# Edge layer: one of two joins of product parts moved from VectorE to GpSimd

## The chip, the cores and the metric

The kernel runs on one core of a Trainium2 chip. The metric is the device time of one execution in microseconds (us). The engines are TensorE (PE, with its weight loads as PEld), VectorE (DVE), ScalarE (ACT), GpSimd (POOL) and SyncE (SP); each works through its own list of instructions in order and waits on semaphores for the others.

## The reference, cut to what matters

The program is a graph network of two layers over 12,500 nodes and 212,500 edges: an attention layer, a layernorm, an edge layer, a second layernorm. The change lies in the edge layer. For every edge it computes, from the 32 features of both end nodes and the direction of the edge:

```python
w  = mlp(emb, fc1_w1, fc1_w2)      # 512 weights of the first product, for each edge
s_t, v_t = first product of (s1, v1, direction) with w
w2 = mlp(emb, fc2_w1, fc2_w2)      # 384 weights of the second product, for each edge
vdot2 = einsum('euk,ek->eu', v_t, sh1) / SQRT3
scal  = a2 * (einsum('eu,euw->ew', s_t, Ass) + einsum('eu,euw->ew', vdot2, Avv))
gates = a2 * (einsum('eu,euw->ew', s_t, Bss) + einsum('eu,euw->ew', vdot2, Bvv))
vecs  = a2 * (einsum('eu,euw->ew', s_t, Csv)[:, :, None] * sh1[:, None, :] + einsum('euk,euw->ewk', v_t, Cvs))
edge_out = concatenate([tanh(scal), (vecs * tanh(gates)[:, :, None]).reshape(E, 24)]) * norm[:, None]
return segment_sum(edge_out, edge_dst, num_nodes)
```

The sum of the `s_t` part and the `vdot2` part in `scal` and `gates` is what the changed instruction adds up.

## The kernel before, in words

Edges stand 128 to a tile and 8 tiles to a block (`T = 8`); there are 208 blocks (`NB`). The engines' lists are loops over blocks, four blocks to one turn of the loop (`RING = 4`), with the first and last blocks written out. In block step `i` an engine works on several blocks at once, at different stages.

TensorE computes the weights of each edge tile into PSUM (`p_w`, `tile_weights`), a pair of tiles at a time, for the first product (net 0, "A") of block `i` and for the second product (net 1, "B") of block `i - 1`. VectorE multiplies them by the edge's values out of PSUM into SBUF: `multiply_a` (L1339, L1345) into `prod`, `multiply_b` (L1393, L1397, L1399) into `prodb`, each four times a block. `prodb` holds, for each edge and each of 8 inputs, 64 values: columns 0 to 47 are the products, and columns 48 to 63 (`OB:QB`) are the second part of columns 0 to 15. `join_b` (L1324) adds columns 48 to 63 onto 0 to 15, for half a block (4 tiles, 128 x 512 elements) at a time: `h = 0` when the third `multiply_b` of the step is out, `h = 1` at the end of the step. TensorE then sums the 8 inputs of each half with matmuls against the identity (`sum_b`, L1121) in the next step.

In order, VectorE's step is: `multiply_a` four times with the middle steps of block `i - 1` between them (`one` L1359 and `two` L1362 after the second, `three` L1367, `four` L1372 and `five` L1377 later), `multiply_b` four times with the message steps of block `i - 2` between them (`one` L1410, `two` L1415, `three` L1422), `vdot_sum` (L1318), `join_b` for `h = 1`. `one` of the middle steps waits for ScalarE's copy of the first sum (L1217), and L1415 waits for L1410.

GpSimd's step is: two gathers (L1012, an indirect DMA each), `halve_a` for the first half (L1020, a DMA that adds one half of `prod` to the other, once VectorE has written it), two gathers, `halve_a` for the second half, one gather, `along` (L1063, a 128 x 384 product), `weigh` (L1054, a 128 x 128 product), three gathers. Gathers are for two blocks ahead. `w_used` counts the tiles that VectorE has taken out of `p_w`; `joined_b` counts the joins.

Of the kernel before, what the change touches and what calls it, by code (L numbers as in the profile page):

```python
# [10 lines left out]
ALU = mybir.AluOpType  # L11
# [4 lines left out]
T = 8  # L16
# [839 lines left out]
def edge_layer(nc, maker, NB, NT, ACC, local, first_i, iota_n, ident, minus_p, acc, table1,  # L856
# [6 lines left out]
    HT = T // 2  # L863
    OA = 48
    OB = 48
    QB = OB + 16
    LAST = 3
    WB = 896
    with ExitStack() as st:
# [42 lines left out]
        row_landed = [sem(f"row_landed{b}") for b in range(2)]  # L912
        nodes_landed = [sem(f"nodes_landed{b}") for b in range(RING)]
        row_abs, hot_n_done, dst_mm = sem("row_abs"), sem("hot_n_done"), sem("dst_mm")
        halved_a, joined_b = [sem("halved_a0"), sem("halved_a1")], sem("joined_b")
        ends_split, ends_read = sem("ends_split"), sem("ends_read")
        w_mm, w_used = sem("w_mm"), sem("w_used")
        suma_mm, suma_copied, sumb_mm = sem("suma_mm"), sem("suma_copied"), sem("sumb_mm")
# [82 lines left out]
        @block.gpsimd  # L1001
        def _(pool):
            def gather(k, b, i, lo, ts):

                if ts[0] == 0:
                    if past(lo, RING):

                        pool.wait_ge(ends_read, i - RING + 1)
                    pool.wait_ge(idx_landed5[b], 16 * (k + 1))
                    pool.nop(nofuse=True)  # L1010
                for t in ts:
                    pool.indirect_dma_start(source[:, b, t], None, table1,  # L1012
                                            bass.IndirectOffsetOnAxis(ap=idx_b[:, b, t:t + 1], axis=0)
                                            ).then_inc(source_landed[b], 16)

            def halve_a(i, lo, h):

                pool.wait_ge(w_used, a_tiles(i, lo) + (h + 1) * HT)
                pool.nop(nofuse=True)
                pool.dma_start(prod[:, h, 0:8].rearrange("p u t o -> p (u t o)"),  # L1020
                               prod[:, h, 8:16].rearrange("p u t o -> p (u t o)"),
                               accum_op=ALU.add).then_inc(halved_a[h], 16)

            def body(k, b, lo):
                i = k * RING + b
                kn, bn = k + (b + 2) // RING, (b + 2) % RING
                ahead = None if lo is None else lo + 2
                if has(lo, -2):
                    gather(kn, bn, i + 2, ahead, range(0, 2))
                if has(lo, 0):  # L1030
                    halve_a(i, lo, 0)
                if has(lo, -2):
                    gather(kn, bn, i + 2, ahead, range(2, 4))
                if has(lo, 0):
                    halve_a(i, lo, 1)
                if has(lo, -2):
                    gather(kn, bn, i + 2, ahead, range(4, 5))
                if has(lo, -1):
                    along((b + 1) % RING, i + 1, None if lo is None else lo + 1)
                if has(lo, 2):  # L1040
                    weigh(b, i - 2, lo)
                if has(lo, -2):
                    gather(kn, bn, i + 2, ahead, range(5, T))

            def weigh(b, i, lo):

                edge_weight = weight_s[:, bass.ds(i * T, T)].unsqueeze(2).to_broadcast([P, T, 16])
                pool.wait_ge(sumb_read, 2 * (i + 1))
                if past(lo, 4):

                    pool.wait_ge(z_done, i - 1)
                    pool.wait_ge(win_mm5, 2 * (i - 1))
                pool.nop(nofuse=True)
                pool.tensor_tensor(z[:, b % 2, :, 0:16], th[:, b % 2], edge_weight, ALU.mult).then_inc(weighted, 1)  # L1054

            def along(b, i, lo):

                pool.wait_ge(ends_split, 4 * (i + 1))
                if past(lo, 1):

                    pool.wait_ge(vdot_done, i)
                pool.nop(nofuse=True)
                pool.tensor_tensor(vr[:], v1[:, b % 2], direction(i).unsqueeze(2).to_broadcast([P, T, 16, 3]), ALU.mult  # L1063
                                   ).then_inc(vr_made, 1)
            gather(0, 0, 0, 0, range(T))
            gather(0, 1, 1, 1, range(T))
            pool.wait_ge(vec_landed, 16)
            pool.wait_ge(weight_landed, 16)
            along(0, 0, 0)
            run(pool, body)  # L1070

        @block.tensor
        def _(pe):
# [13 lines left out]
            def body(k, b, lo):  # L1087
                i = k * RING + b

                def weights(*tiles, net):  # L1090

                    for t in tiles:
                        if has(lo, net):
                            tile_weights(k, b, i, lo, t, net)

                def sum_a(h, us):

                    if not has(lo, h):
                        return
                    if us[0] == 0:  # L1100
                        pe.wait_ge(halved_a[h], 16 * (i + 1 - h))
                        if past(lo, 1) and h == 0:

                            pe.wait_ge(suma_copied, i)
                    for u in us:
                        mm = pe.matmul(p_suma[:, h * HT * OA:(h + 1) * HT * OA], ident[:], prod[:, h, u],  # L1106
                                       start=(u == 0), stop=(u == 7))
                    if us[-1] == 7:
                        mm.then_inc(suma_mm, 1)

                def sum_b(h, us):

                    if not has(lo, 2):
                        return
                    if us[0] == 0:
                        pe.wait_ge(joined_b, 2 * (i - 2) + 1 + h)
                        if past(lo, 3) and h == 0:

                            pe.wait_ge(sumb_read, 2 * (i - 2))
                    for u in us:  # L1120
                        mm = pe.matmul(p_sumb[:, h * HT * OB:(h + 1) * HT * OB], ident[:], prodb[:, h, :, u, 0:OB],  # L1121
                                       start=(u == 0), stop=(u == 7))
                    if us[-1] == 7:
                        mm.then_inc(sumb_mm, 1)

                def windows(h):

                    if not has(lo, 3):
                        return
                    if h == 0:  # L1130
                        pe.wait_ge(weighted, i - 2)
                        pe.wait_ge(z_done, i - 2)
                        pe.wait_ge(hot_done, i - 2)
                    if past(lo, 4):

                        pe.wait_ge(win_added5, 2 * T * (i - 3))
                    for t in range(h * HT, (h + 1) * HT):
                        q = t % HT * F
                        mm = pe.matmul(p_win[q:q + F, h * P:(h + 1) * P], z[:, (b - 3) % 2, t, 8:8 + F], hot[:, (b - 3) % 2, t],  # L1139
                                       start=True, stop=True, tile_position=(0, q))  # L1140
                    mm.then_inc(win_mm5, 1)


                weights(2, 3, net=0)
                sum_a(1, range(0, 8))
                weights(4, 5, net=0)
                sum_b(0, range(0, 4))
                weights(6, 7, net=0)
                sum_b(0, range(4, 8))
                weights(0, 1, net=1)  # L1150
                if has(lo, -1):
                    destinations(k + (b + 1) // RING, (b + 1) % RING, i + 1, None if lo is None else lo + 1)
                sum_b(1, range(0, 4))
                weights(2, 3, net=1)
                sum_b(1, range(4, 8))
                weights(4, 5, net=1)
                windows(0)
                windows(1)
                weights(6, 7, net=1)
                sum_a(0, range(0, 4))  # L1160
                if has(lo, -1):
                    for t in range(2):
                        tile_weights(k + (b + 1) // RING, (b + 1) % RING, i + 1, None if lo is None else lo + 1, t, 0)
                sum_a(0, range(4, 8))
# [116 lines left out]
        def _(dve):  # L1281
# [36 lines left out]
                dve.tensor_reduce(s1[:, b % 2, :, :, 2], vr[:], AX_X, ALU.add  # L1318
                                  ).then_inc(vdot_done, 1)

            def join_b(i, lo, h):

                dve.wait_ge(w_used, b_tiles(i, lo) + (h + 1) * HT)
                dve.tensor_tensor(prodb[:, h, :, :, 0:16], prodb[:, h, :, :, 0:16], prodb[:, h, :, :, OB:QB], ALU.add  # L1324
                                  ).then_inc(joined_b, 1)

            def multiply_a(b, i, lo, t):

# [97 lines left out]
            def body(k, b, lo):  # L1426
# [9 lines left out]
                for n, steps in enumerate(message):  # L1436
                    if has(lo, 1):
                        multiply_b(b - 1, i - 1, i, lo, 2 * n)
                        if n == 2:
                            join_b(i, lo, 0)  # L1440
                    for step in steps:
                        step()
                if has(lo, -1):
                    vdot_sum(b + 1, i + 1, None if lo is None else lo + 1)
                if has(lo, 1):
                    join_b(i, lo, 1)
            vdot_sum(0, 0, 0)
            run(dve, body)

# [65 lines left out]
```

## Time and profile before

| | |
|---|---|
| median of 3 runs | 5872.0 us (5870.69 to 5872.83) |
| the profiled execution | 5875.15 us |
| its span | 5873.3 us |
| PE busy | 4137.1 us (70%) |
| DVE busy | 4730.2 us (81%) |
| POOL busy | 4058.8 us (69%) |
| ACT busy | 2487.0 us (42%) |

The span is the time from the first to the last instruction; busy is the time in which an engine had at least one instruction in flight. Instructions of one engine overlap a little at their ends, so the distance between two starts is often shorter than the time shown for the first. The edge layer is the stretch from about 2440 to 5835 us.

### The profile page before, as it was taken

The page shows a single profiled execution, that of the slowest core. Times are in us where ns is not written, and L with a number is a line of the kernel's source. Part 1 is how long each engine was busy: PE and PEld are TensorE (multiplying, and loading weights), DVE is VectorE, ACT ScalarE, POOL GpSimd, SP SyncE. Part 2 cuts the span into 40 slices and gives each one's busy share as a digit, 9 for nine tenths or more (in the row PEclk, how much of TensorE's full clock was granted, in tenths as well). Part 3 has the DMA queues.
Part 4 walks back from the last instruction along what each step waited for, and adds up shares of the span by engine and source line. Part 5 has one row for each costly group of instructions (what it writes and reads, how often), then busy time and mean ns, then how long its engine had stood idle before and what let it go on. Part 6 is the DMA issues. An engine that isn't in the chain of part 4 may idle for free. (4 is left out here: it accounts for less than half of the span.)

```text
span 5873.3 us, 131057 instructions
## 1 busy us (share of the span) xinstructions
PE 4137.1 (70%) x29696; PEld 3302.1 (56%) x29696; DVE 4730.2 (81%) x10763; ACT 2487.0 (42%) x7419; POOL 4058.8 (69%) x4187
## 2 busy tenths in 40 slices
PE   3233344433433333499999999999999999999997
PEld 2122222222222223378777777777778777777776
DVE  3355566655555556699999999999999999999998
ACT  0000011100000000266666666666666666666665
POOL 4777777777777760467777777777777777777774
PEclk9966666665666666699999999999999999999998
DMA  4222222222222220788888888888888888888884
GB/s 100 47 59 59 65 63 65 58 59 59 59 59 59 57 54 12 174 173 176 173 176 173 174 174 175 173 174 176 174 174 176 174 173 176 174 175 174 174 175 95
DMA packets 630073, 739.44 MB, mean 126 GB/s; under 512 B 383736, under 2 KB 527736, under 8 KB 627800
## 3 DMA queue, kind: packets, MB, share of 16 engines
q0 software_dynamic: 166400, 384.48, 37.1%
q1 hardware_dynamic: 463240, 351.18, 21.4%
q14 instruction: 404, 3.31, 0.2%
q8 instruction: 29, 0.48, 0.0%
HBM read 313.88 MB, written 94.20 MB: 69 GB/s over the span
## 5 line engine op out<-in xcount | busy, mean ns | idle before, releaser
L1012 POOL DMA_INDIRECT source<-table,idx_b x1664 | 1722.1, 1035 | 705.3 <-issue 486.2
L494 POOL DMA_INDIRECT rows<-table,idx_c x1664 | 1609.6, 967 | 573.8 <-issue 506.8
L1121 PE MATMUL p_sumb<-prodb,ident 128*128 128x192 f32 x6656 | 1235.1, 328 | 1.1 <-DVE prodb L1324 1.1
L1106 PE MATMUL p_w<-prod,ident 128*128 128x192 f32 x6656 | 1208.1, 330 | 23.0 <-DMA prod<-prod 20.5
L564 PE MATMUL win<-hot,rows 128*35 128x128 f32 x3328 | 650.6, 375 | 754.6 <-DVE hot L800 731.2
L1106 PEld LDWEIGHTS p_w<-prod,ident 128*128 128x128 f32 x6656 | 1095.7, 190 | 124.1 <-DMA prod<-prod 58.6
L1121 PEld LDWEIGHTS p_sumb<-prodb,ident 128*128 128x128 f32 x6656 | 1099.7, 190 | 65.8 <-DVE prodb L1324 1.7
L564 PEld LDWEIGHTS win<-hot,rows 128*35 128x35 f32 x3328 | 501.0, 159 | 975.3 <-issue 611.2
L1084 PE MATMUL p_w<-w_part,hid 96*128 96x512 bf16 (+1 forms) x3328 | 915.1, 356 | 178.8 <-DVE prod L1345 89.3
L812 DVE TENSOR_TENSOR acc<-acc,win 35x128 f32 x1664 | 464.6, 279 | 468.3 <-issue 255.4
L1339 DVE TENSOR_TENSOR prod<-p_w,v 128x768 f32<-128x768 f32 x832 | 789.3, 949 | 6.9 <-PE p_w L1106 6.9
L1345 DVE TENSOR_TENSOR prod<-p_w,s 128x768 f32<-128x768 f32 x832 | 789.8, 949 | 0.0
L1020 POOL DMA_DIRECT2D prod<-prod x416 | 410.8, 988 | 455.5 <-DVE prod L1345 390.9
L1084 PEld LDWEIGHTS p_w<-w_part,hid 96*128 96x128 bf16 x3328 | 306.5, 97 | 438.5 <-DVE prodb L1399 196.6
L800 DVE TENSOR_SCALAR hot<-p_a,local,ex_e 128x128 f32<-128x128 f32 x1664 | 538.2, 394 | 0.0
L1226 ACT ACTIVATE absd<-iota_n,local 128x128 f32<-128x128 f32 x1664 | 508.8, 388 | 5.2
L1269 ACT ACTIVATE acc<-p_win,acc 32x1 f32 x1664 | 419.8, 252 | 114.0 <-PE p_win L1139 77.4
L1393 DVE TENSOR_TENSOR prodb<-p_w,in_b 128x384 f32<-128x384 f32 x832 | 456.9, 549 | 1.3 <-PE p_w L1084 1.3
L1399 DVE TENSOR_TENSOR prodb<-p_w,vt 128x384 f32<-128x384 f32 x832 | 456.9, 549 | 0.0
L1271 ACT ACTIVATE acc<-p_win 32x127 f32 x1664 | 417.7, 251 | 0.0
L1397 DVE TENSOR_TENSOR prodb<-p_w,in_b 128x256 f32<-128x256 f32 x832 | 346.0, 416 | 0.0
L608 ACT ACTIVATE hid<-p_hid 128x512 f32<-128x512 f32 x104 | 61.8, 595 | 634.2 <-PE p_hid L528 634.2
(175 smaller groups left out, 4044.3 us busy)
## 6 DMA issues: line engine op xcount, KB each, us to landing
prod<-prod POOLq DMA_DIRECT2D x416, 768.0 KB
dst_row<-local_d SPq DMA_DIRECT2D x208, 512.0 KB
hid<-hid_d SPq DMA_DIRECT2D x208, 384.0 KB
hid_d<-high SPq DMA_DIRECT2D x312, 128.0 KB
nodes<-parts_d SPq DMA_DIRECT2D x1664, 24.0 KB
rows<-table,idx_c POOLq DMA_INDIRECT x1664, 2.5
hid_d<-middle SPq DMA_DIRECT2D x208, 128.0 KB
source<-table,idx_b POOLq DMA_INDIRECT x1664
```

Of the source, the lines that this page charges most:

```text
L494: pool.indirect_dma_start(rows[:, s, t], None, table, bass.IndirectOffsetOnAxis(ap=idx_c[:, s, t:t + 1], axis=0)).then_inc(rows_landed[s][ ...
L564: mm = pe.matmul(win[h][0:R0, j * P:(j + 1) * P], rows[:, s, b * T + t], hot[:, b % 2, t], start=True, stop=True)
L800: dve.tensor_scalar(hot[:, b % 2, t], p_iota, local[:, bass.ds(i * T + t, 1)], ex_e[:, b * T + t:b * T + t + 1], ALU.is_equal, ALU.mult).t ...
L812: dve.tensor_tensor(acc[:, bass.ds(bases[t], P)], acc[:, bass.ds(bases[t], P)], win[t // 4][0:R0, t % 4 * P:(t % 4 + 1) * P], ALU.add).the ...
L1012: pool.indirect_dma_start(source[:, b, t], None, table1, bass.IndirectOffsetOnAxis(ap=idx_b[:, b, t:t + 1], axis=0)).then_inc(source_lande ...
L1084: pe.matmul(p_ws[:, to:to + wide], hid[:, (b - net) % RING, t // HT, net, t % HT * P:(t % HT + 1) * P], w_part[:, first:first + wide], sta ...
L1106: mm = pe.matmul(p_suma[:, h * HT * OA:(h + 1) * HT * OA], ident[:], prod[:, h, u], start=(u == 0), stop=(u == 7))
L1121: mm = pe.matmul(p_sumb[:, h * HT * OB:(h + 1) * HT * OB], ident[:], prodb[:, h, :, u, 0:OB], start=(u == 0), stop=(u == 7))
L1226: act.activation(absd[:, t], iota_n[:], ACT.Abs, bias=local[:, bass.ds((i - 2) * T + t, 1)]).then_inc(abs_done, 1)
L1339: dve.tensor_tensor(o[:, :, :, 24:48], pw[:, 384:640].rearrange("p (u o) -> p u o", o=8).unsqueeze(2).to_broadcast([P, 32, 3, 8]), v1[:, r ...
L1345: dve.tensor_tensor(o[:, :, :, 0:24], pw[:, 0:1280].rearrange("p (t o) -> p t o", t=2)[:, :, 0:384], s1[:, r, t:t + 2].rearrange("p t u c ...
L1393: dve.tensor_tensor(q[:, :, :, 0:24], pw[:, 256:896].rearrange("p (t o) -> p t o", t=2)[:, :, 0:192].rearrange("p t (u o) -> p t u o", u=8 ...
```

## The change

`join_b` is now two functions. GpSimd gets `join_b` for the first half (128 x 512 elements in SBUF, both inputs `prodb`), placed between `along` and `weigh`; VectorE keeps only the second half, at the end of its step. The semaphore `joined_b` becomes one for each half.

```diff
-        halved_a, joined_b = [sem("halved_a0"), sem("halved_a1")], sem("joined_b")
+        halved_a, joined_b = [sem("halved_a0"), sem("halved_a1")], [sem("joined_b0"), sem("joined_b1")]
@@ GpSimd, body
                 if has(lo, -1):
                     along((b + 1) % RING, i + 1, None if lo is None else lo + 1)
+                if has(lo, 1):
+                    join_b(i, lo)
                 if has(lo, 2):
                     weigh(b, i - 2, lo)
+            def join_b(i, lo):
+
+                pool.wait_ge(w_used, b_tiles(i, lo) + HT)
+                pool.nop(nofuse=True)
+                pool.tensor_tensor(prodb[:, 0, :, :, 0:16], prodb[:, 0, :, :, 0:16], prodb[:, 0, :, :, OB:QB], ALU.add
+                                   ).then_inc(joined_b[0], 1)
@@ TensorE, sum_b
-                        pe.wait_ge(joined_b, 2 * (i - 2) + 1 + h)
+                        pe.wait_ge(joined_b[h], i - 1)
@@ VectorE
-            def join_b(i, lo, h):
-
-                dve.wait_ge(w_used, b_tiles(i, lo) + (h + 1) * HT)
-                dve.tensor_tensor(prodb[:, h, :, :, 0:16], prodb[:, h, :, :, 0:16], prodb[:, h, :, :, OB:QB], ALU.add
-                                  ).then_inc(joined_b, 1)
+            def join_b(i, lo):
+
+                dve.wait_ge(w_used, b_tiles(i, lo) + T)
+                dve.tensor_tensor(prodb[:, 1, :, :, 0:16], prodb[:, 1, :, :, 0:16], prodb[:, 1, :, :, OB:QB], ALU.add
+                                  ).then_inc(joined_b[1], 1)
@@ VectorE, body
                         multiply_b(b - 1, i - 1, i, lo, 2 * n)
-                        if n == 2:
-                            join_b(i, lo, 0)
                     for step in steps:
                         step()
                 if has(lo, -1):
                     vdot_sum(b + 1, i + 1, None if lo is None else lo + 1)
                 if has(lo, 1):
-                    join_b(i, lo, 1)
+                    join_b(i, lo)
```

## Rows read from the trace of the kernel before

**Rows 1.** Stages; columns are length, busy us of each engine (instructions), clock, DMA share, GB/s.
```profile
0.00:2300.00 2300.00, 886.55 (x4508) 579.60 (x4508) 1299.27 (x4179) 199.74 (x329) 1610.15 (x1670) 0.67 0.27 59
2500.00:5600.00 3100.00, 2938.72 (x22864) 2463.32 (x22863) 3043.98 (x5908) 2088.69 (x6486) 2226.31 (x2288) 1.00 0.82 174
```
**Rows 2.** Waits from 3000 to 5400 us: total us, times, longest us.
```profile
POOL prod L1020 <- DVE prod L1345: 261.5, 233, 1.9
PE p_w L1084 <- DVE prodb L1399: 54.6, 203, 0.8
DVE in_b L1359 <- ACT suma L1217: 32.8, 37, 1.3
```
**Rows 3.** GpSimd's groups from 3000 to 5400 us: busy us, mean ns | idle before us <-releasers.
```profile
L1020 POOL DMA_DIRECT2D prod<-prod x295 | 291.5, 988 | 309.4 <-DVE prod L1345 261.5 <-issue 47.4
...
L1054 POOL TENSOR_TENSOR z<-th,weight_s 128x128 f32<-128x128 f32 x148 | 82.5, 558 | 0.3
```
**Rows 4.** VectorE in an ordinary step, timeline: start us, us, instruction.
```profile
4014.35 0.55 DVE L1399 TENSOR_TENSOR prodb<-p_w,vt 128x384 f32<-128x384 f32 x1
...
4016.07 0.69 DVE L1324 TENSOR_TENSOR prodb<-prodb 128x512 f32<-128x512 f32 x1
4016.67 0.35 DVE L1410 TENSOR_TENSOR msg<-cv,vec_s 128x192 f32<-128x192 f32 x1
4017.06 0.36 DVE L1415 TENSOR_TENSOR msg<-msg,cv 128x192 f32<-128x192 f32 x1
4017.34 0.55 DVE L1393 TENSOR_TENSOR prodb<-p_w,in_b 128x384 f32<-128x384 f32 x1
```
**Rows 5.** GpSimd in the same step and up to its next wait, timeline.
```profile
4012.29 0.99 POOL L1020 DMA_DIRECT2D prod<-prod  x1 [0.51 <-DVE prod L1345]
4013.58 1.06 POOL L1012 DMA_INDIRECT source<-table,idx_b  x1 [0.31 <-issue]
4014.60 1.00 POOL L1063 TENSOR_TENSOR vr<-v,vec_s 128x384 f32<-128x384 f32 x1
4015.49 0.47 POOL L1054 TENSOR_TENSOR z<-th,weight_s 128x128 f32<-128x128 f32 x1
4016.12 1.49 POOL L1012 DMA_INDIRECT source<-table,idx_b  x1 [0.16 <-issue]
4017.91 0.95 POOL L1012 DMA_INDIRECT source<-table,idx_b  x1 [0.30 <-issue]
...
4024.04 0.99 POOL L1020 DMA_DIRECT2D prod<-prod  x1 [1.43 <-DVE prod L1345]
...
4028.19 0.99 POOL L1020 DMA_DIRECT2D prod<-prod  x1 [0.52 <-DVE prod L1345]
```
**Rows 6.** A step in which GpSimd ran late, timeline of GpSimd.
```profile
3133.21 0.99 POOL L1020 DMA_DIRECT2D prod<-prod  x1 [1.32 <-issue]
...
3135.52 1.01 POOL L1063 TENSOR_TENSOR vr<-v,vec_s 128x384 f32<-128x384 f32 x1
3136.40 0.94 POOL L1054 TENSOR_TENSOR z<-th,weight_s 128x128 f32<-128x128 f32 x1
3137.49 0.98 POOL L1012 DMA_INDIRECT source<-table,idx_b  x1 [0.16 <-issue]
```
**Rows 7.** The same late step, timeline of VectorE.
```profile
3136.12 0.96 DVE L1324 TENSOR_TENSOR prodb<-prodb 128x512 f32<-128x512 f32 x1
3137.00 0.55 DVE L1410 TENSOR_TENSOR msg<-cv,vec_s 128x192 f32<-128x192 f32 x1
3137.59 0.36 DVE L1415 TENSOR_TENSOR msg<-msg,cv 128x192 f32<-128x192 f32 x1
3137.87 0.55 DVE L1393 TENSOR_TENSOR prodb<-p_w,in_b 128x384 f32<-128x384 f32 x1
```
**Rows 8.** GpSimd's products in the last stage, 5780 to 5873 us, grouped by line.
```profile
L232 POOL TENSOR_TENSOR y<-y,x_again 128x448 f32<-128x448 f32 x7 | 7.9, 1129 | 21.9 <-DMA x_again<-rows_d 15.1 <-DVE y L265 6.8
L235 POOL TENSOR_TENSOR y<-y,stat 128x448 f32<-128x448 f32 x7 | 6.6, 940 | 0.8
```
**Rows 9.** The step after a turn of ScalarE's loop: ScalarE, VectorE, GpSimd, timelines.
```profile
3205.83 0.25 ACT L1271 ACTIVATE acc<-p_win 32x127 f32 x1
3209.10 0.49 ACT L1217 ACTIVATE suma<-p_w 128x384 f32<-128x384 f32 x1 [3.02 <-issue]
3209.75 0.22 DVE L1359 TENSOR_TENSOR in_b<-suma 128x64 f32<-128x64 f32 x1 [1.02 <-ACT suma L1217]
3218.34 0.69 DVE L1324 TENSOR_TENSOR prodb<-prodb 128x512 f32<-128x512 f32 x1
3218.40 0.88 POOL L1054 TENSOR_TENSOR z<-th,weight_s 128x128 f32<-128x128 f32 x1
3219.53 0.36 DVE L1415 TENSOR_TENSOR msg<-msg,cv 128x192 f32<-128x192 f32 x1
3219.81 0.55 DVE L1393 TENSOR_TENSOR prodb<-p_w,in_b 128x384 f32<-128x384 f32 x1
```

## The prediction, made before the changed kernel was run

> **What bounds the kernel now.** I read the stages first. In the attention layer no changed instruction runs. In the edge layer (the stretch from 2500 to 5600 us) VectorE is busy 3043.98 of 3100 us, 98.2%, TensorE 94.8%, GpSimd 71.8%, and the granted clock is full [rows 1]. So VectorE sets the pace. The waits say the same: VectorE's one wait of weight is for ScalarE's copy L1217, 32.8 us in 37 times within 2400 us, while the others wait for VectorE, GpSimd 261.5 us before its halving DMA L1020, TensorE 54.6 us before its weights [rows 2]. An ordinary step, from one L1020 of the second half to the next, is 4028.19 - 4012.29 = 15.90 us long [rows 5]; with the longer ones the mean is 2400 / 148 = 16.2 us [rows 3]. Of the 208 blocks some 206 meet the change in full.
>
> GpSimd is nearer to its limit than 71.8% says: before each gather lie 0.30 us that count as idle though nothing is waited for. Its true slack in an ordinary step is the idle time of 1.43 us before the first L1020 less those 0.30, so 1.13 us, and 0.51 less 0.30, so 0.21 us, before the second [rows 5].
>
> **The change part by part.** I use the ordinary step of [rows 4, 5] as the clock.
>
> What VectorE loses: the first L1324. It is 0.69 us long, but from its start to the next start are 16.67 - 16.07 = 0.60 us [rows 4]. That is what each step gets back if all else stays.
>
> What GpSimd gets: a product of 128 x 512 elements. The trace has none of this size on GpSimd. From below: 448 elements with one operand repeated took 0.94 us; nearer, 448 elements with two full operands 1.129 us [rows 8]. Adding 64 elements at the slope between 128 and 384 elements, (1.00 - 0.47) / 256 = 2.07 ns each [rows 5], gives 1.26 us. From above: 384 elements in 1.00 us, in proportion 1.33 us [rows 5]. From start to start such instructions take some 0.1 us less than their length (L1063: 15.49 - 14.60 = 0.89 against 1.00). I take 1.17 us from start to start, near the row of two full operands, with 0.94 and 1.33 as ends.
>
> When it runs: L1063 is issued at 4014.60 and hands over at 4015.49 [rows 5]. The second `multiply_b`, for which the join waits, ends at 14.35 + 0.55 = 4014.90 [rows 4], and GpSimd needs some 0.5 us to see a semaphore (the 0.51 before L1020), so the join can start right at 4015.49, where L1054 starts now. It holds until 15.49 + 1.17 = 4016.66.
>
> What this does to VectorE decides the forecast. A step in which GpSimd ran late shows the two engines excluding each other. L1324 was issued at 3136.12 while GpSimd's L1063 (from 3135.52) was running, and took 0.96 us in place of 0.69; L1054, issued at 3136.40, then took 0.94 in place of 0.47; L1410, issued at 3137.00, took 0.55 in place of 0.35 [rows 4 to 7]. Each waited for the one before it on the other engine. L1324 and L1410 read two operands from SBUF; L1399, which reads one from PSUM, kept its 0.55 us beside L1063 at 4014.60 [rows 4, 5].
>
> The Trainium skill states this as a rule (SBUF — State Buffer, SBUF: two separate sides): a VectorE instruction with two SBUF inputs and a GpSimd instruction that reads SBUF take one port pair in turn, and the second to come is blocked until the first is done. By that rule, the trace agrees: the extra 0.27, 0.47 and 0.20 us of rows 6 and 7 are such blocks, and the rule speaks against this change.
>
> In the changed kernel VectorE, without the first L1324, issues L1410 at 4016.07. GpSimd's join holds until 4016.66: L1410 waits 0.59 us, and the saving is spent. Then GpSimd's L1054, issued at 4016.66, waits for L1410 (0.20 us, an estimate from what L1410 itself lost behind a shorter product), works some 0.27 us (128 x 2.07 ns), to 4017.13; L1415, due 0.39 us after L1410 [rows 4], at 4017.05, waits some 0.1 us. Sum for an ordinary step: -0.60 + 0.59 + 0.10 = +0.09 us.
>
> The other steps. After each turn of ScalarE's loop its copy L1217 starts 3.02 us after its last work, waiting for no one, and VectorE stands 1.02 us [rows 9]; 37 such waits in 148 steps [rows 2, 3], one in four. ScalarE sets the time at which that wait ends, so what VectorE loses or gains at the end of the step before is swallowed: in one step of four the change costs nothing. In the step with the wait itself, L1054 is at 3218.40 and L1324 at 3218.34 [rows 9]. Now L1410 is issued there, just ahead of the join, and L1415, 0.39 us later, must wait for the join: 0.20 + 1.17 - 0.39 = 0.98 us. Less 0.60 for the instruction removed and the 0.20 that L1410 loses here today, that is +0.18; if the join comes first, L1410 waits its whole 1.17 and it is 1.17 + 0.10 - 0.60 - 0.20, about +0.5. I take +0.25. Where GpSimd itself is late (L1020 held by its own issue, 47.4 us in the group [rows 3]; I take one step in eight), L1410 goes first at 3136.12, the join holds from 3136.40 to 3137.57, and L1415, due at 3136.51, waits 1.06 us; less 0.60 and the 0.27 + 0.20 lost today [rows 6, 7], that is 0.
>
> Sum over four steps: 0.25 + 0 + 1.5 x 0.09 + 0.5 x 0 = 0.39 us, so 0.10 us a step, x 206 = +20 us.
>
> GpSimd's own budget: it gets 1.17 us and 0.2 for L1054's wait, and gives back 1.49 - 0.95 = 0.54 us, by which the gather beside L1324 and L1410 is held up now [rows 4, 5]. Net 0.83 us against a slack of 1.13 + 0.21: it stays under VectorE's pace, and the halving DMAs still go out when VectorE allows. Behind the join stand L1054, whose result VectorE's L1422 needs only after the last `multiply_b`, more than a microsecond later, and gathers for two blocks ahead: hidden, while that slack lasts; without it each 0.1 us would delay L1020, the sum behind it and so VectorE's L1359 by as much. TensorE's first-half sum takes the join only in the next step. The changed semaphores cost nothing.
>
> The profiled execution took 5875.15 us, 3.15 over the median. 5875.15 + 20 = 5895; on the scale of the median 5892.
>
> **The rivals.** (1) VectorE keeps its saving, because the exclusion is weaker for this pair or the join ends sooner. With no wait at all: -0.60 us in three steps of four, 0.45 x 206 = -93 us, 5779. With the low end of 0.94 us for the join the wait of L1410 is 0.36: -0.14 in such steps, some -22 us, 5850. For it: VectorE is the bound and TensorE has 5% left [rows 1]. Against it: in rows 6 and 7 the same two instructions of VectorE did wait. Its middle is some 5825.
>
> (2) The join is longer on GpSimd than the nearest rows, since it reads and writes runs of 16 out of every 64 values, or its wait is seen late. Each 0.1 us more costs VectorE 0.1 us, since L1410 waits for it, and from 0.5 us more GpSimd's slack is gone and L1020 goes out late. At 1.6 us: 0.10 + 0.43 = 0.53 a step, about +109 us, 5981. Against it: L1063, with its short runs of 3, costs no more by element than L232 [rows 5, 8].
>
> (3) Saving and wait cancel: the join takes 1.08 us, and the time is 5872.
>
> **How the numbers follow.** The forecast case, a mutual wait that costs a little more than the saving, gets 0.53, with its own range 5870 to 5930; rival 1 gets 0.25, rival 2 gets 0.12, rival 3 gets 0.10. About 0.2% (12 us) is what a measurement tells from no change. Slower: 0.41 from the forecast case and 0.12 from rival 2, 0.53. Faster: 0.25 from rival 1 and 0.02 from the forecast case, 0.27. Same: 0.20. The range runs from 5825, the middle of rival 1, to 5955, short of rival 2 at its dearest.
>
> **What would show it.** Right: in the ordinary step L1410 is 0.85 to 1.0 us long in place of 0.35, beside the join on GpSimd; the new instruction is 1.2 to 1.3 us long; the gather behind L1054 falls from 1.49 to about 1.0; the idle time before the first L1020 falls from 1.43 to some 0.6; the ordinary step is 15.9 to 16.1 us. Wrong: L1410 stays at 0.35 and the step at 15.3 (rival 1), or L1020 waits for GpSimd's own issue and the step passes 16.3 (rival 2). Were L1063 to move to another place in VectorE's step, the whole sum would have to be made anew.

## The result

| | before | changed |
|---|---|---|
| median | 5872.41 us (5870.69 to 5873.65, 4 runs) | 5901.15 us (5898.63 to 5902.32, 4 runs) |
| ratio to before, 95% interval | | 1.0049 [1.0037, 1.0061] |
| span of the profiled execution | 5873.3 us | 5900.5 us |
| mean step, 3000 to 5400 us | 16.27 us (146 steps) | 16.41 us (145 steps) |

The change made the kernel 28.7 us slower; 20 us slower was forecast. The step lengths here and below run from the first L1339 (L1348 in the changed kernel) of one step to that of the next, in VectorE's timeline. The unrounded means differ by 0.140 us a step, and times 206 steps that is 28.9 us, so the whole difference lies in the edge layer's steps. The attention layer's busy times are as they were.

In the changed kernel GpSimd's join is L1051, its `weigh` L1063 and its `along` L1072 (before: L1054 and L1063). VectorE's message steps are L1419, L1424 and L1431 (before: L1410, L1415, L1422), and its second join is L1333 (before: L1324). The stages, which answer to [rows 1]:

```profile
0.00:2300.00 2300.00, 884.45 (x4508) 578.68 (x4508) 1299.91 (x4178) 199.74 (x329) 1609.57 (x1670) 0.67 0.27 59
2500.00:5600.00 3100.00, 2902.83 (x22679) 2446.18 (x22677) 3053.72 (x5669) 2072.69 (x6430) 2394.35 (x2457) 1.00 0.81 173
```

VectorE ran 239 instructions fewer in the same 3100 us and was busy 10 us more. Which ones grew stands in the groups of 3000 to 5400 us (busy us, mean ns):

```profile
L1051 POOL TENSOR_TENSOR prodb<-prodb 128x512 f32<-128x512 f32 x146 | 194.5, 1332 | 0.0
L1419 DVE TENSOR_TENSOR msg<-cv,vec_s 128x192 f32<-128x192 f32 x146 | 164.2, 1125 | 0.0
L1333 DVE TENSOR_TENSOR prodb<-prodb 128x512 f32<-128x512 f32 x146 | 98.8, 677 | 0.0
L1424 DVE TENSOR_TENSOR msg<-msg,cv 128x192 f32<-128x192 f32 x146 | 72.0, 493 | 5.0
```

L1419 does the same 192 elements as L1410 of before, which took 0.35 us in an ordinary step [rows 4]; it now takes 1.125 us in the mean. An ordinary step of the changed kernel, GpSimd's timeline first and VectorE's behind it, which answers to [rows 4, 5]:

```profile
3108.28 1.00 POOL L1072 TENSOR_TENSOR vr<-v,vec_s 128x384 f32<-128x384 f32 x1
3109.16 1.33 POOL L1051 TENSOR_TENSOR prodb<-prodb 128x512 f32<-128x512 f32 x1
3110.38 0.60 POOL L1063 TENSOR_TENSOR z<-th,weight_s 128x128 f32<-128x128 f32 x1
3111.13 0.98 POOL L1012 DMA_INDIRECT source<-table,idx_b  x1 [0.16 <-issue]
...
3117.82 0.99 POOL L1020 DMA_DIRECT2D prod<-prod  x1 [0.52 <-DVE prod L1354]
...
3109.29 0.55 DVE L1408 TENSOR_TENSOR prodb<-p_w,vt 128x384 f32<-128x384 f32 x1
3109.75 0.97 DVE L1419 TENSOR_TENSOR msg<-cv,vec_s 128x192 f32<-128x192 f32 x1
3110.75 0.44 DVE L1424 TENSOR_TENSOR msg<-msg,cv 128x192 f32<-128x192 f32 x1
3111.12 0.54 DVE L1402 TENSOR_TENSOR prodb<-p_w,in_b 128x384 f32<-128x384 f32 x1
```

L1419 is issued at 3109.75, while the join holds from 3109.16, and is 0.97 us long: 0.62 us of waiting where 0.60 us of work was removed. L1408, which runs beside the join and reads one operand from PSUM, keeps its 0.55 us. L1424 then waits 0.08 us for L1063. The ordinary step is 16.00 us in place of 15.90.

A late step, in which GpSimd's second L1020 comes 0.87 us late, answers to [rows 6, 7], GpSimd first:

```profile
3141.12 1.02 POOL L1072 TENSOR_TENSOR vr<-v,vec_s 128x384 f32<-128x384 f32 x1
3142.01 1.34 POOL L1051 TENSOR_TENSOR prodb<-prodb 128x512 f32<-128x512 f32 x1
...
3141.73 1.84 DVE L1419 TENSOR_TENSOR msg<-cv,vec_s 128x192 f32<-128x192 f32 x1
3143.61 0.44 DVE L1424 TENSOR_TENSOR msg<-msg,cv 128x192 f32<-128x192 f32 x1
```

L1419 was issued 0.28 us before the join started, and still waited for `along` and for the whole join: 1.49 us. Before, VectorE's L1324 in the same place got in between `along` and `weigh` [rows 6, 7]. These steps went from 16.38 to 16.87 us.

### The profile page after: what moved, and what is told of

It is laid out like the page before. It is cut to its first block and busy times, and to the rows that moved or that the text cites. A ratio compares the mean times of both kernels' runs of the same rounds, so it can differ in the third digit from the quotient of the medians.

```text
span 5900.5 us, 131115 instructions
## 1 busy us (share of the span) xinstructions
PE 4123.7 (70%) x29696; PEld 3305.8 (56%) x29696; DVE 4767.0 (81%) x10555; ACT 2488.9 (42%) x7419; POOL 4265.1 (72%) x4395
## 5 line engine op out<-in xcount | busy, mean ns | idle before, releaser
L1012 POOL DMA_INDIRECT source<-table,idx_b x1664 | 1669.9, 1004 | 701.8 <-issue 482.6
L1115 PE MATMUL p_w<-prod,ident 128*128 128x192 f32 x6656 | 1202.6, 329 | 9.0 <-DMA prod<-prod 8.6
L1115 PEld LDWEIGHTS p_w<-prod,ident 128*128 128x128 f32 x6656 | 1096.8, 190 | 92.6 <-DMA prod<-prod 26.2
L1348 DVE TENSOR_TENSOR prod<-p_w,v 128x768 f32<-128x768 f32 x832 | 786.9, 946 | 7.2 <-PE p_w L1115 7.2
L1020 POOL DMA_DIRECT2D prod<-prod x416 | 410.6, 987 | 288.9 <-DVE prod L1354 239.6
L1408 DVE TENSOR_TENSOR prodb<-p_w,vt 128x384 f32<-128x384 f32 x832 | 456.8, 549 | 0.0
```

Source lines behind the costliest of these rows:

```text
L1012: pool.indirect_dma_start(source[:, b, t], None, table1, bass.IndirectOffsetOnAxis(ap=idx_b[:, b, t:t + 1], axis=0)).then_inc(source_lande ...
L1348: dve.tensor_tensor(o[:, :, :, 24:48], pw[:, 384:640].rearrange("p (u o) -> p u o", o=8).unsqueeze(2).to_broadcast([P, 32, 3, 8]), v1[:, r ...
L1408: dve.tensor_tensor(q[:, :, :, 24:48].rearrange("p t u (k o) -> p (t u) k o", k=3), pw[:, 448:576].rearrange("p (u o) -> p u o", o=8).unsq ...
```

## The experiments

The theory was exclusion: an instruction of VectorE with two operands in SBUF and a product on GpSimd run one after the other, and the join took back what it saved. The rivals were a fuller list on GpSimd that delays the halving DMAs, and a VectorE that was not the bound at all.

**Message steps moved away from the join (e1).**

```diff
-                return [[], [], [one, two], [three]]
+                return [[], [], [], [one, two, three]]
```

> The changed kernel, with VectorE's message steps one and two moved behind its fourth multiply_b, just ahead of step three, so that VectorE has no instruction with two SBUF operands while GpSimd joins. Theory 1 (exclusion: the join on GpSimd holds up the message steps for as long as VectorE saved): the wait goes, L1419 falls from 0.97 to 0.35 us, the ordinary step from 16.00 to 15.3 or 15.4 us, and the time to some 5790 to 5810. Theory 2 (GpSimd's fuller list delays the halving DMAs and the sum behind them): nothing of that is changed, 5895 to 5905. Theory 3 (VectorE was not the bound, TensorE would not let it run faster): 5865 to 5900.

Measured: 5854.53 us, ratio to before 0.9966 [0.9953, 0.9978], 47 us under the changed kernel. An ordinary step, GpSimd first, then VectorE:

```profile
3103.78 1.33 POOL L1051 TENSOR_TENSOR prodb<-prodb 128x512 f32<-128x512 f32 x1
3105.00 0.47 POOL L1063 TENSOR_TENSOR z<-th,weight_s 128x128 f32<-128x128 f32 x1
...
3105.62 0.39 DVE L1419 TENSOR_TENSOR msg<-cv,vec_s 128x192 f32<-128x192 f32 x1
3106.05 0.36 DVE L1424 TENSOR_TENSOR msg<-msg,cv 128x192 f32<-128x192 f32 x1
3106.44 0.42 DVE L1431 TENSOR_TENSOR z<-msg,z 128x192 f32<-128x192 f32 x1
```

The join is as long as before and is over when L1419 comes, which falls to 0.39 us; the step is 15.45 us. The mechanism is as the exclusion theory has it, and nothing of this follows from a fuller list on GpSimd. The time stays above the forecast 5790 to 5810 us: 73 of the 147 steps pass without a wait of VectorE, 59 of them at 15.45 us, and in the other 74 VectorE waits for ScalarE's copy. In the waits (3000 to 5400 us) two have grown:

```profile
PEld p_w L1115 <- DMA prod<-prod: 142.1, 142, 2.1
DVE in_b L1368 <- ACT suma L1226: 81.6, 74, 2.3
```

VectorE waited 32.8 us in 37 times for that copy before [rows 2]; now 81.6 us in 74 times. GpSimd's first L1020, which had 1.43 us of idle time ahead of it [rows 5], waits for VectorE in only 2 of the 147 steps now, and in some goes out 0.65 us behind its usual place. ScalarE's timeline parts the 81.6 us in two. In 30 steps, 52.2 us, the copy was held by ScalarE's own issue, as in 33 steps and 31.6 us of the kernel before. In 44 steps, 29.5 us, it waited for TensorE's sum (L1115): 4 steps and 1.2 us before, and none in the changed kernel, so rival 2's chain plays no part there. With the exclusion gone, TensorE's sum begins to hold VectorE, for about a third of the wait. How much of that comes from GpSimd's fuller list is not shown: the wait of L1115 (L1106 before) for the halving DMA is 101.7 us in 147 times already in e2, where GpSimd got nothing.

**The control: the same move with both joins on VectorE (e2).** The edit is the one above, in the kernel before.

> The kernel before, with the same move of the message steps and both joins on VectorE: the control for the run above. Theory 1: VectorE's list is as long as before, 5872 within 0.2% (a few us less, where L1410 waited for L1054 in late steps). If the move by itself brought a gain, this run shows it: the run above would then owe it to the move and not to the end of the exclusion.

Measured: 5888.49 us, 1.0025 [1.0016, 1.0035]: not the same, 15 us slower. The ordinary step is 16.04 us, 0.14 more than before: L1410, L1415 and L1422 now stand in a row, and from the start of L1415 to the next start are 0.39 us in place of 0.28 [rows 4]. So e1 owes nothing to the move. Between e2 and e1 the join changed engine without a clash, and the ordinary step fell by 16.04 - 15.45 = 0.59 us, the saving of 0.60 almost whole; the time fell by 34 us.

**The saving alone (e3).**

```diff
                         if n == 2:
-                            join_b(i, lo, 0)
+                            dve.wait_ge(w_used, b_tiles(i, lo) + HT)
+                            dve.sem_inc(joined_b, 1)
```

> The kernel before without the join of the first half: columns 48 to 63 of that half are not added, so this leaves part of the sum out. It prices the saving by itself, with nothing added to GpSimd. Theory 1: -0.60 us in the ordinary step (15.30), swallowed in the one of four that ends in ScalarE's late copy, so 5872 - 93 = 5779, 5765 to 5795. Theory 3: TensorE or the chain of sum and copy takes over at once, 5850 to 5872. Theory 2 says the same as theory 1 here.

The kernel leaves out the sum of columns 48 to 63 for the first half. Measured: 5816.52 us, 0.9904 [0.9888, 0.9921]: 57 us, not 93. The ordinary step is 15.30 us, 0.60 less, so VectorE was the bound there. What is missing stands in the steps with ScalarE's late copy:

```profile
3136.44 0.23 DVE L1359 TENSOR_TENSOR in_b<-suma 128x64 f32<-128x64 f32 x1 [2.42 <-ACT suma L1217]
```

That wait was 1.02 us in [rows 9]. In sum VectorE waited for ScalarE 78.4 us in 53 times, against 32.8 in 37 [rows 2]. That is 45.6 us more in 2400, 0.30 us a step: 0.60 - 0.30 = 0.30 us, x 206 = 62 us, near the 57 measured. The forecast let ScalarE swallow the gain of one step in four; it swallows half.

**The addition alone (e4).** The kernel before, with this on GpSimd between `along` and `weigh`:

```diff
+                if has(lo, 1):
+                    join_copy(i, lo)
...
+            def join_copy(i, lo):
...
+                pool.wait_ge(w_used, b_tiles(i, lo) + HT)
+                pool.nop(nofuse=True)
+                pool.tensor_tensor(spare[:], ident[:].unsqueeze(1).to_broadcast([P, HT, P]),
+                                   iota_n[:].unsqueeze(1).to_broadcast([P, HT, P]), ALU.add).then_inc(spare_made, 1)
```

> The kernel before with an additional product of 128 x 512 elements on GpSimd (two SBUF operands, a result that nothing reads) at the place where the changed kernel has its join; both joins stay on VectorE. It prices the addition by itself. Theory 1: the first L1324 waits 0.59 us for it, L1054 then waits for L1324, and L1410 0.2 us for L1054: the ordinary step 16.7 us (+0.8), in three of four steps, 5872 + 122 = 5994, 5960 to 6020. Theory 2 (a fuller list alone, of 1.2 us against 1.3 us of slack): 5872 to 5900, with L1324 at 0.69 us as before.

Measured: 6036.4 us, 1.028 [1.0263, 1.0297]: +163 us, above the range I gave. An ordinary step, GpSimd first:

```profile
3131.34 1.33 POOL L1055 TENSOR_TENSOR spare<-ident,iota_n 128x512 f32<-128x512 f32 x1
3132.57 0.92 POOL L1067 TENSOR_TENSOR z<-th,weight_s 128x128 f32<-128x128 f32 x1
...
3131.92 1.31 DVE L1337 TENSOR_TENSOR prodb<-prodb 128x512 f32<-128x512 f32 x1
3133.16 0.55 DVE L1423 TENSOR_TENSOR msg<-cv,vec_s 128x192 f32<-128x192 f32 x1
```

The first join on VectorE (L1337) waits 0.63 us, L1067 for it, L1423 for that one 0.20 us; the step is 16.73 us (+0.83, with +0.8 forecast). The added product shares no tile with VectorE's instructions and still holds them up, so the wait is not for data. The sum went wrong elsewhere: the loss was not swallowed in one step of four, for VectorE's wait for ScalarE had little to give (it went from 32.8 to 9.3 us), and the late steps lost 1.2 us each (17.6 in place of 16.38).

The two halves of the change, -57 and +163 us, don't add up to +29, since what a loss costs depends on the slack that it meets. From e3 to the changed kernel the ordinary step grew by 0.70 us (15.30 to 16.00), but the time only by 85 us: VectorE's wait for ScalarE fell from 78.4 to 26.5 us and took up the rest.

**More waits ahead of the join (e5).**

```diff
+                if past(lo, 4):
...
+                    pool.wait_ge(sumb_read, 2 * (i - 1))
+                    pool.wait_ge(z_done, i - 3)
+                    pool.wait_ge(win_mm5, 2 * (i - 3))
                 pool.wait_ge(w_used, b_tiles(i, lo) + HT)
```

> The changed kernel with three more waits ahead of the join, the ones that weigh has (they are long satisfied). In steps where GpSimd is late, VectorE's L1419 was issued during along and still waited for along and the join, 1.84 us long and the step 16.87 us, while before, in the same place, L1324 got in between along and weigh. Theory A (the engine whose next instruction stands ready at the hand-over wins, and the join stands ready because it has one wait and not three): with the waits of weigh the join loses, the late steps fall from 16.87 to about 16.4 and the time by some 15 of 206 steps in 146, 0.5 us each: -8 to -10 us, about 5892. Theory B (the number of waits plays no part): late steps stay at 16.87 and the time at 5900 within 5 us.

Measured: 5899.42 us, 1.0049 [1.0032, 1.0066], and the late steps still 16.86 to 16.90 us with an L1424 (the first message step in this kernel) of 1.84 us. Theory A falls: the number of waits ahead of the join does not decide who comes first at the hand-over.

**A write in place of the join (e6).**

```diff
...
-                pool.tensor_tensor(prodb[:, 0, :, :, 0:16], prodb[:, 0, :, :, 0:16], prodb[:, 0, :, :, OB:QB], ALU.add
-                                   ).then_inc(joined_b[0], 1)
+                pool.memset(spare[:], 0.0).then_inc(joined_b[0], 1)
```

> The changed kernel with a memset of 1024 bf16 values in place of GpSimd's join: GpSimd is busy at the same place but reads nothing from SBUF. The join of the first half is left out, so part of the sum is missing. If VectorE waits because GpSimd reads SBUF: L1419 at 0.35 us, ordinary step 15.30 and the time as without the join, 5810 to 5830. If any GpSimd instruction blocks VectorE's two-operand ones: L1419 at 0.6 us or more and an ordinary step of 15.5 to 15.9, 5850 or more (the memset should take some 0.6 to 1 us and so cover the issue of L1419).

The kernel leaves out the first half's join. Measured: 5825.2 us, 0.9922 [0.9906, 0.9939]. GpSimd, then VectorE:

```profile
3108.14 1.02 POOL L1054 MEMSET spare<- 128x1024 bf16 x1
3109.06 0.47 POOL L1065 TENSOR_TENSOR z<-th,weight_s 128x128 f32<-128x128 f32 x1
...
3108.74 0.35 DVE L1421 TENSOR_TENSOR msg<-cv,vec_s 128x192 f32<-128x192 f32 x1
3109.12 0.62 DVE L1426 TENSOR_TENSOR msg<-msg,cv 128x192 f32<-128x192 f32 x1
```

L1421 ran at 3108.74 in the middle of the memset with its full speed, 0.35 us. L1426, 0.38 us later, met `weigh`, which reads, and waited 0.26 us. So the forecast 15.30 us came in only 13 steps; in the largest group, some 40, that wait makes it 15.57. It is the reading on GpSimd that blocks, as the Trainium skill has it (SBUF — State Buffer, Who interferes with whom): against an instruction of VectorE with two SBUF inputs only a GpSimd instruction that reads SBUF contends.

**The join behind `weigh` (e8).**

```diff
-                if has(lo, 1):
-                    join_b(i, lo)
                 if has(lo, 2):
                     weigh(b, i - 2, lo)
+                if has(lo, 1):
+                    join_b(i, lo)
```

> The changed kernel with GpSimd's join behind weigh and not ahead of it. weigh then runs at 11.45 us of the step and the join can start at 12.0 to 12.1, about when VectorE issues L1419 (12.03). Exclusion theory: if L1419 is first, the join waits 0.2 us and L1424, due at 12.42, waits for it to 13.4, about 1.0 us; if the join is first, L1419 waits 1.2 us. Either way the ordinary step is 15.30 + 1.0 to 1.2 = 16.3 to 16.5 us, and the time 5940 to 5990. Theory 2 (only the amount of work on GpSimd counts, not its place): 5900 as with the change.

Measured: 5925.24 us, 1.0088 [1.0071, 1.0104]. GpSimd, then VectorE:

```profile
3131.63 1.31 POOL L1051 TENSOR_TENSOR prodb<-prodb 128x512 f32<-128x512 f32 x1
...
3131.85 1.31 DVE L1419 TENSOR_TENSOR msg<-cv,vec_s 128x192 f32<-128x192 f32 x1
3133.20 0.36 DVE L1424 TENSOR_TENSOR msg<-msg,cv 128x192 f32<-128x192 f32 x1
```

GpSimd has the same work as in the changed kernel, in another order. The join starts 0.37 us later in the step, L1419 waits 0.96 in place of 0.62 us, and the ordinary step is 16.26 us. The time lies below the range I gave (5940 to 5990), which took the wait at 1.0 to 1.2 us in every step; but it is 24 us above the changed kernel, where the rival (only the amount counts) had no difference.

**Message steps moved and spread (e7).** As e1, with step `one` in front of `vdot_sum`, `two` behind it, the second join, then `three` (`one` also gets a wait, not shown):

```diff
-                    for step in steps:
-                        step()
+                late = message[3]
+                for step in late[:1]:
+                    step()
                 if has(lo, -1):
                     vdot_sum(b + 1, i + 1, None if lo is None else lo + 1)
+                for step in late[1:2]:
+                    step()
                 if has(lo, 1):
                     join_b(i, lo)
+                for step in late[2:]:
+                    step()
```

> The changed kernel with VectorE's message steps behind the fourth multiply_b and spread: one, then vdot_sum, two, the join of the second half, three, so that none waits for the one right before it (one gets a wait for the step three of the block before, for safety). With the steps in a row the move itself cost 0.14 us a step (16.04 against 15.90 with both joins on VectorE). Exclusion theory: the ordinary step falls from 15.45 to about 15.3. If VectorE is still the bound in the mean, the time falls by some 15 us from 5854, to 5840; if GpSimd's full list is the bound there (its L1020 waited for its own issue), it stays at 5850 to 5858.

Measured: 5834.18 us, 0.9936 [0.992, 0.9953]. It beats both kernels: 37 us under the kernel before and 67 us under the changed one. The ordinary step is 15.22 us. The mean step is 16.07, since VectorE waits for ScalarE's copy 95.5 us in 68 times; the first L1020 goes out at 4.37 us of the step in place of 4.11, and waits for VectorE in one step alone. In 33 of the 68 steps, 73.9 us, the copy was held by ScalarE's own issue, in 35, 21.6 us, by TensorE's sum. So VectorE still sets the ordinary step, and most of what it gains there goes into the wait after a turn of ScalarE's loop; what GpSimd's later L1020 costs is not shown.

## Why the prediction was right, step by step

- **VectorE is the bound, and the first join is worth 0.60 us.** Right for the ordinary step: 15.90 to 15.30 us in e3. But less of it could ever reach the time than was assumed (57 us, not 93), so rival 1 was priced too high at its far end.
- **The join on GpSimd.** Forecast 1.2 to 1.3 us long and 1.17 from start to start; measured a little more, 1.33 and 3110.38 - 3109.16 = 1.22. That is the proportion from L1063 (1.00 us for 384 elements, 2.60 ns each [rows 5]), my upper end; L232, at 1129 / 448 = 2.52 ns [rows 8], is the cheaper by element, where I had written that L1063 costs no more. It started right behind `along`, as forecast.
- **The wait of the first message step.** Forecast 0.59 us, measured 0.62. That of the second: 0.10 forecast, 0.08 measured. The ordinary step: +0.09 forecast, +0.10 measured. e1, e6 and e8 show the cause: the wait goes when the two don't meet or when GpSimd does not read, and grows when they meet later.
- **GpSimd's budget.** The gather behind `weigh` fell from 1.49 to 0.98 us and the idle time before the first L1020 from 1.43 to 0.52 (forecast: 1.0 and 0.6). L1020 still waited for VectorE, so rival 2 did not come.
- **The late steps: the term that was mis-sized.** I took them at 0, one step in eight, with VectorE's message step going first. In the 145 steps that I counted, 15, one in ten, were 16.87 us long, 0.49 more than the 16.38 of before: 15 x 0.49 / 145 = 0.051 us a step, 10 us in all. In place of VectorE's message step the join went first. This is the greater part of the difference between the forecast 20 and the measured 28.7 us.
- **The steps with ScalarE's late copy.** I took +0.25 for each and 0 for the step ahead of it. In lengths from L1339 to L1339 the step ahead counts its +0.09 and the swallowing falls into this one, so the forecast is +0.16 here. The 33 steps in which the copy was held by ScalarE's own issue went from 17.24 to 17.41 us (32 of them now): +0.17. In 23 of these 32 the join went first, which I had as the dearer case; in 9, L1419. Before, 4 more steps of 16.50 us had a short wait; now 5 steps have none and take some 16.3; ahead of 4 of these 5 stands a late step, whose loss of 0.49 us was swallowed. Over all 37 the mean went from 17.16 to 17.25: +0.09. VectorE's wait fell from 32.8 us in 37 times [rows 2] to 26.5 in 32. Taken over all 37, +0.16 was some 4 us too dear for the whole kernel, and that luck hid a part of what the late steps cost.

With these the sum is 93 x 0.10 / 145 = 0.064, and 0.051, and 37 x 0.09 / 145 = 0.023, together 0.138 us a step, x 206 = 28 us.

What stays open is who goes first when both engines stand ready at the end of a GpSimd product. Behind `along`, VectorE's L1324 came before `weigh` in the kernel before [rows 6, 7], and the same instruction waited for the added product in e4 (2.19 us); L1419 waited for the join in the changed kernel. In e8's late steps L1419 stood ready at the same place behind `along`, with `weigh` next, and did not get in:

```profile
3147.51 1.00 POOL L1072 TENSOR_TENSOR vr<-v,vec_s 128x384 f32<-128x384 f32 x1
3148.41 0.46 POOL L1063 TENSOR_TENSOR z<-th,weight_s 128x128 f32<-128x128 f32 x1
3148.77 1.31 POOL L1051 TENSOR_TENSOR prodb<-prodb 128x512 f32<-128x512 f32 x1
...
3148.12 2.19 DVE L1419 TENSOR_TENSOR msg<-cv,vec_s 128x192 f32<-128x192 f32 x1
```

It stood for all three products, 2.19 us for 0.35. So neither the VectorE instruction (L1324 came first in one kernel and last in another) nor the GpSimd instruction that comes next (so did `weigh`) settles it, and e5 excludes the number of waits. I have no cause that the runs bear out.

## What to carry to other kernels

Work taken off the bounding engine is only worth what its neighbours don't take back. Before a product that reads SBUF goes to GpSimd, look in the timeline for what VectorE issues during it: here an instruction with two SBUF operands stood for the rest of the product, and one with an operand from PSUM did not. So when you move such work, move the clashing instructions out of its way too. Here the same move cost 29 us without that and gained 37 us with it (e7). And price the gain with the work simply left out: it shows at once what the next bound lets through.

## What the runs showed that I had not expected

- In e8 `weigh`, with the join behind it, took 0.36 us from start to next start (3131.63 - 3131.27), where a gather followed 0.63 us after its start [rows 5].
- An instruction of VectorE with two SBUF operands can wait for two or three products of GpSimd in a row: L1419 was 1.84 us long though it was issued 0.28 us before the second of them started, and 2.19 us long in e8, where it was issued ahead of two.
- In the ordinary step, three small dependent instructions of VectorE in a row cost 0.14 us a step more than with other work between them (e2 against before); spread again, the step was 0.23 us shorter (15.45 to 15.22, e1 to e7).
